# Attention scores for the row maxima made a pair of heads at a time instead of four, in a fused three-layer conditioned transformer kernel

## The chip, the cores and the metric

The kernel runs on one core of one Trainium2 chip. The metric is device time in microseconds, from the first to the last instruction of the program, as a median of several executions. One execution was also taken with the hardware profiler, and all rows below are from that one.

## What is computed

The input is `x` of 32 batch items, each 256 tokens by 288 features, with a condition vector per item. Three transformer layers follow one another, and a rotation at the end. Cut to what matters here, a layer is

```python
xn   = ln(x) * (1 + sc_msa) + sh_msa
q, k, v = split(xn @ w_qkv + b_qkv)           # 16 heads of 18 features
q, k = normalised per head (layers 0 and 2 only)
attn = softmax(q @ k.T * 18**-0.5)            # 256 x 256 for each head
x    = x + g_msa * ((attn @ v) @ w_proj + b_proj)
xn2  = ln(x) * (1 + sc_mlp) + sh_mlp
x    = x + g_mlp * (gelu(xn2 @ w1 + b1) @ w2 + b2)   # 288 -> 1152 -> 288
# behind layer 2: x_rot = x + (z R - z) U.T, z = x U, R a 64 x 64 rotation per item
```

## The kernel before, in words

All activations of one batch item are in SBUF as 2 tiles of 128 tokens. A preamble makes the modulation vectors and the rotations. Then each layer is a loop over the 32 items, and the loop is pipelined by hand: one pass of it is a **slot**, `slot(a, m, d, p, nxt)`, in which five items are at different stages. `nxt` is normalised and put through the query-key-value product (`A_qkv`, six products `f` = 0 to 5), `p` has its queries and keys turned and the maxima of its scores taken, `a` goes through softmax, the product with V and the projection, `m` through the MLP, and `d` through the last part of the down projection. In layer 2, `d` also goes through the rotation (`R_turn`, `R_z`, `R_y`, `R_out`, `R_x3`). Each engine has its own instruction list for a slot, written out in an order chosen by hand, and semaphores tie the lists together. An engine works through its list strictly in that order, so a wait holds up all that stands behind it.

**Scores and maxima.** Queries and keys lie with four heads on 128 partitions, 32 partitions to a head (`SLOT = 32`), so a score product contracts over 32 partitions and four of them can sit side by side in TensorE's array. The PSUM tensor `S` has four banks, one to a head. `A_scores(n, g)` on TensorE (L1105) makes the scores of quad `g` (heads 4g to 4g+3): for each of two tiles of queries, four matmuls of 32x256. `A_max(n, p)` on VectorE (L869) reduces the two banks of pair `p` to maxima, eight of them per item. Quad `g` may start when both maxima of quad `g-1` are taken. When all eight are, `A_negmax` (L876) writes the negated maxima to `nm4`, `A_turn_max` (L1113) turns them on TensorE, and `A_scoresT` (L1133), in the next slot, makes the transposed scores once more with the maxima subtracted, four matmuls deep, for the exponential `A_exp` (L627).

**Around it, in the same slot.** The MLP's up projection is `M_up(m, f)` for `f` = 2, 3, 4 (L1185), on two PSUM banks in turn. ScalarE evacuates it by `M_gelu(m, f)` (L575) into `hf`, two buffers in turn, GpSimd rounds it (`M_hh`, L504), and VectorE takes the remainder (`M_hl`, L860). `M_gelu(m, f)` for `f` >= 2 waits for `M_hl(m, f-2)`, which frees its buffer. Behind `M_gelu(m, 4)` ScalarE's list has `load_table` (L619) and then the evacuations of `A_qkv` (L596). `A_qkv(n, f)` for `f` >= 2 waits on TensorE for the evacuation of `A_qkv(n, f-2)`; `A_qkv(n, 0)` waits for the first operation of `A_x1` (L916), which is VectorE's residual step of item `a` behind the projection `A_proj`. `M_down(m, 0, lo, hi)`, called as `down0` (L1224), is the down projection for the first 128 tokens. In layer 2 it starts once `M_gelu(m, 4)` is done.

**Layer 2's rotation.** `R_out` (L1261) writes two banks of `S` once the maxima of pairs 0 to 6 are taken, `R_x3` (L936) adds them on VectorE behind `A_negmax`, and SyncE's list has the store of item `d` behind that and, behind the store, the load of the next item into `xld` (`load_x`). `A_stats` (L752) on VectorE waits for that load. The chain goes on over normalisation (L776 to L845) to the turn of queries and keys on TensorE (`A_turn_qk`, L1083).

Of the kernel before, what the change touches and what calls it, by code (L numbers as in the profile page):

```python
# [44 lines left out]

PER_RUN = dict(
    a_x=16, a_g=16, a_st=1, a_ve=1, a_rs=1, a_xn=2, a_xT=2, a_xf=3, a_xh=2, a_xl=1, a_qkv=6, a_qkvd=6,
    a_sq=1, a_hs=1, a_nrm=1, a_v=2, a_T=4, a_qhi=2, a_khi=2, a_qlo=2, a_klo=2, a_S=8, a_mx=8,
    a_nm=1, a_nmT=1, a_nmc=1, a_ex=8, a_pv=4, a_o=2, a_oT=2, a_on=4, a_nT=2, a_oh=2, a_ol=2,
    a_pr=2, a_prd=2, a_xa=16, a_x1=2, a_warm=2,  # L50
    m_g=16, m_bn=2, m_st=1, m_ve=1, m_rs=1, m_xn=2, m_gb=1, m_xb=1, m_xT=2, m_xf=3, m_xh=3, m_xl=1, m_h=5,
# [10 lines left out]
def build(nc, t):  # L62
    with ExitStack() as ctx:
# [239 lines left out]
        for layer in range(LAYERS):  # L303
# [44 lines left out]
            with ExitStack() as lc:  # L348
# [191 lines left out]
                def _(act):  # L540
# [80 lines left out]
                    def A_exp(n, p, g, h):  # L621
                        if g == 1 and h == 0 and p is not None and eps is not None:
                            wait(act, "a_hs", qk_run(p), 1)
                        if g >= 2:
                            wait(act, "a_pv", n, g - 1)
                        wait(act, "a_S", n, QUADS + g + 1)
                        act.activation(pT[:, g % 2, 2 * h:2 * h + 2, :], S[:, 2 * h:2 * h + 2, :], ACT.Exp, scale=float(HD) ** -0.5).then_inc(s["a_ex"], 1)  # L627

                    def A_ohi(n):
# [95 lines left out]
                def _(dve):  # L725
# [136 lines left out]
                                          ALU.subtract).then_inc(s["m_hl"], 1)  # L862

                    def A_max(n, p):
                        wait(dve, "a_S", n, p // 2 + 1)
                        if p == 0:
                            wait(dve, "a_nm", n, 0)
                        r = 2 * (p % 2)
                        dve.tensor_reduce(mx[:, p, :, :], S[:, r:r + 2, :].rearrange("p a (t k) -> p a t k", t=NT),  # L869
                                          AX.X, ALU.max).then_inc(s["a_mx"], 1)  # L870
# [67 lines left out]
                    def slot(a, m, d, p, nxt):  # L938
                        if a is not None:
                            done = [(min(a + k, last) if isinstance(a, int) else a + k) - first for k in (2, 1, 0)] + [a - 2 - first if d is not None else 0]  # L940
                        elif m is not None or d is not None:
                            done = B, B, B, (B - 2 if m is not None else B - 1)
                        else:
                            done = (0 if p is None else 1), 0, 0, 0
                        state["from"] = base + done[0] * STEPS_X + done[1] * STEPS_P + done[2] * STEPS_A + done[3] * STEPS_M
                        state["k"] = 0
                        if p is not None and a is None and layer == 0:
                            dve.wait_ge(set_done, 14)
                        if a is not None and m is None:
                            low_m_mix(dve, layer)  # L950
                        if m is not None:
                            M_stats(m)
                        if nxt is not None:
                            A_stats(nxt)
                        if p is not None and eps is not None:
                            A_heads_sum(p)
                        if nxt is not None:
                            A_norm(nxt)
                            if a is None and p is None:
                                parameters()  # L960
                                if layer == 0:
                                    low_a(dve, layer)
                        if m is not None:
                            if isinstance(m, int) and m == first:
                                dve.wait_ge(v_lo, NCH * (layer + 1))
                        if d is not None and rot:
                            M_x2(d, 0)
                        if m is not None:
                            M_norm(m)
                        if d is not None and not rot:  # L970
                            M_x2(d, 0)
                        if p is not None and eps is not None:
                            A_heads_rstd(p)
                        if d is not None and rot:
                            M_x2(d, 1)
                        if p is not None and eps is not None:
                            A_heads_norm(p, None)
                        if d is not None and not rot:
                            M_x2(d, 1)
                        if nxt is not None:  # L980
                            A_xl(nxt)
                        if a is not None:
                            A_oraw(a, 0)
                            A_oraw(a, 1)
                        if m is not None:
                            M_xl(m)
                        if a is not None:
                            A_out(a)
                        if p is not None:
                            A_lo(p, 0)  # L990
                            A_lo(p, 1)
                            A_max(p, 0)
                            A_max(p, 1)
                        if a is not None:
                            A_olo(a)
                        if m is not None:
                            M_hl(m, 0)
                        if p is not None:
                            A_max(p, 2)
                            A_max(p, 3)  # L1000
                        if m is not None:
                            M_hl(m, 1)
                            M_hl(m, 2)
                        if a is not None:
                            A_x1(a)
                        if p is not None:
                            A_max(p, 4)
                            A_max(p, 5)
                        if m is not None:
                            M_hl(m, 3)  # L1010
                            M_hl(m, 4)
                        if p is not None:
                            A_max(p, 6)
                            A_max(p, 7)
                            A_negmax(p)
                        if d is not None and rot:
                            R_x3(d)
                        if a is None and m is not None and layer < LAYERS - 1:
                            wait(dve, "a_pr", last, 0)
                            low_a(dve, layer + 1)  # L1020
                        assert state["k"] == STEPS_X * (nxt is not None) + STEPS_P * (p is not None) + STEPS_A * (a is not None) + STEPS_M * (d is not None)
# [5 lines left out]
                def _(pe):  # L1027
# [64 lines left out]
                            A_turn_quads(S[:, 2 * f, :], qs, f).then_inc(s["a_T"], 1)  # L1092
                            A_turn_quads(S[:, 2 * f + 1, :], ks, f).then_inc(s["a_T"], 1)

                    def A_scores(n, g):

                        if g == 0:
                            wait(pe, "a_qlo", n, 2)
                            wait(pe, "a_klo", n, 2)
                        else:  # L1100
                            wait(pe, "a_mx", n, 2 * g)
                        for i in range(NT):
                            for a in range(4):
                                rows = slice(SLOT * a, SLOT * (a + 1))
                                op = pe.matmul(S[:, a, i * T:(i + 1) * T], qT[rows, 0, g, i * P:(i + 1) * P], kT[rows, 0, g, :],  # L1105
                                               start=True, stop=True)
                        op.then_inc(s["a_S"], 1)

# [154 lines left out]
                    def slot(a, m, d, p, nxt):  # L1263
# [61 lines left out]
                        if a is not None:  # L1325
                            A_turn_n(a)
                        score(0)
                        up(2)
                        up(3)
                        score(1)  # L1330
                        if a is not None:
                            A_proj(a)
                        up(4)
                        score(2)
                        if nxt is not None and p is None:
                            pe.wait_ge(w_lo, NCH * (layer + 1))
                        turns = rot and d is not None
# [2 lines left out]
                        qkv(0)  # L1340
                        if turns:
                            R_turn(d, 1, m)
                        down0(0, 8)
                        qkv(1)
                        if turns:
                            R_z(d)
                        qkv(2)
                        if turns:
                            R_y(d)
                        down0(8, 16)  # L1350
                        score(3)
                        qkv(3)
                        qkv(4)
                        if turns:
                            R_out(d, p)
                        down0(16, 27)
                        if p is not None:
                            A_turn_max(p)
                        qkv(5)

                    slots(pe, slot)
# [443 lines left out]
```

## Time and profile before

| | us |
|---|---|
| median of 3 runs | 4818.21 |
| lowest, highest | 4814.98, 4821.86 |
| profiled execution, whole time | 4821.86 |
| profiled execution, span from first to last instruction | 4820.1 |
| TensorE busy (share of the span) | 4250.8 (88%) |
| VectorE busy | 3660.6 (76%) |
| ScalarE busy | 2302.1 (48%) |
| GpSimd busy | 1114.8 (23%) |
| mean granted TensorE clock, of full speed | 0.943 |

In the rows, PE is TensorE's matmuls, PEld its weight loads, DVE VectorE, ACT ScalarE, POOL GpSimd, SP SyncE. A time is in us unless marked ns; L1105 is line 1105 of the kernel. Busy shares are averages over stages with different limits.

### The profile page before, as it was taken

The numbers are of one execution on the slowest core, as the hardware profiler recorded it, in microseconds if no ns is written. First come the engines' busy times: TensorE is split into PE (matmuls) and PEld (weight loads), VectorE is DVE, ScalarE is ACT, GpSimd is POOL, SyncE is SP. The second block draws the span as 40 slices with busy tenths as digits, with TensorE's granted clock in tenths as the row PEclk, the third lists the DMA queues.
The fourth block names the chain that finished last, engine by engine and source line by source line (L and its number), as shares of the span: only waits on it lengthen the run. The fifth ranks groups of instructions, "written<-read, shape, count | busy, mean of one in ns | idle before, by whom it ended". The sixth has DMA issues, their size and how long they took to land. (4 is left out here: it accounts for less than half of the span.)

```text
span 4820.1 us, 124616 instructions
## 1 busy us (share of the span) xinstructions
PE 4250.8 (88%) x46073; PEld 3595.5 (75%) x46073; DVE 3660.6 (76%) x7659; ACT 2302.1 (48%) x3894; POOL 1114.8 (23%) x2045
## 2 busy tenths in 40 slices
PE   6754899999999977999999999949989989898998
PEld 4543788888888865888888888737777777777776
DVE  5665889999888845777777777658778787877874
ACT  1212555555555534555555555435454444545443
POOL 1002222222222222222222222212222222222211
PEclk7576999999999988999999999979999999999998
DMA  3001111111111111111111111110010100001000
GB/s 76 21 0 52 32 29 29 29 29 29 29 29 29 27 54 30 30 29 29 29 29 29 29 29 29 37 43 24 20 30 20 28 21 28 21 20 30 20 26 18
DMA packets 122230, 141.59 MB, mean 29 GB/s; under 512 B 14446, under 2 KB 117780, under 8 KB 122112
## 3 DMA queue, kind: packets, MB, share of 16 engines
q1 hardware_dynamic: 121968, 139.75, 10.6%
q8 instruction: 80, 1.31, 0.1%
q14 instruction: 38, 0.31, 0.0%
q10 hardware_dynamic: 144, 0.22, 0.0%
HBM read 110.87 MB, written 29.06 MB: 29 GB/s over the span
## 5 line engine op out<-in xcount | busy, mean ns | idle before, releaser
L869 DVE TENSOR_REDUCE mx<-S 128x4 f32<-128x1024 f32 x768 | 902.7, 1217 | 190.3 <-PE S L1105 187.4
L627 ACT ACTIVATE pT<-S 128x1024 f32<-128x1024 f32 x768 | 745.3, 1023 | 363.2 <-PE S L1133 358.9
L575 ACT ACTIVATE hf<-M 128x512 f32<-128x512 f32 (+1 forms) x480 | 266.2, 555 | 841.8 <-DVE hl L860 597.1
L504 POOL TENSOR_SCALAR hh<-hf 128x512 fp32r<-128x512 f32 (+1 forms) x480 | 286.8, 602 | 1037.2 <-ACT hf L575 1016.4
L1133 PE MATMUL S<-qT,kT 32*128 32x256 f32 x9216 | 427.3, 296 | 65.6 <-ACT pT L627 62.8
L1146 PE MATMUL A<-pT,V 128*32 128x256 f32 x6144 | 416.0, 389 | 26.6 <-ACT pT L627 26.6
L1133 PEld LDWEIGHTS S<-qT,kT 32*128 32x128 f32 x9216 | 330.3, 186 | 138.8 <-ACT pT L627 90.3
L1185 PE MATMUL M<-xh,w_hi 128*128 128x256 f32 x1728 | 365.9, 293 | 3.5 <-POOL xh L480 3.5
L1224 PE MATMUL M<-w_lo,hh 128*128 128x288 f32 x1728 | 351.6, 304 | 0.0
L1185 PE MATMUL M<-xh,w_lo 128*128 128x256 f32 x1728 | 345.0, 281 | 0.0
L1185 PE MATMUL M<-xl,w_hi 128*128 128x256 f32 x1728 | 341.1, 281 | 0.2 <-DVE xm L792 0.2
L1040 PE MATMUL A<-wqkv_hi,xh 128*128 128x288 f32 x1152 | 281.7, 326 | 61.7 <-DVE x L916 54.0
L1224 PE MATMUL M<-w_hi,hh 128*128 128x288 f32 x1728 | 307.4, 304 | 25.3 <-ACT hf L575 24.2
L860 DVE TENSOR_TENSOR hl<-hf,hh 128x512 fp32r<-128x512 f32 (+1 forms) x480 | 295.5, 648 | 25.9 <-POOL hh L504 23.0
L1224 PEld LDWEIGHTS M<-w_lo,hh 128*128 128x128 f32 x1728 | 263.7, 189 | 38.9 <-issue 38.6
L1224 PEld LDWEIGHTS M<-w_hi,hh 128*128 128x128 f32 x1728 | 249.9, 190 | 46.5 <-ACT hf L575 32.5
L1185 PEld LDWEIGHTS M<-xh,w_hi 128*128 128x128 f32 x1728 | 270.1, 191 | 17.0 <-ACT hf L552 4.2
L1224 PE MATMUL M<-w_hi,hl 128*128 128x288 f32 x1728 | 278.5, 300 | 3.4 <-DVE hl L860 3.4
L1146 PEld LDWEIGHTS A<-pT,V 128*32 128x32 f32 x6144 | 161.2, 110 | 158.4 <-ACT pT L627 51.6
L1185 PEld LDWEIGHTS M<-xh,w_lo 128*128 128x128 f32 x1728 | 266.2, 189 | 0.0
L1185 PEld LDWEIGHTS M<-xl,w_hi 128*128 128x128 f32 x1728 | 265.4, 189 | 0.9 <-DVE xm L792 0.8
L1046 PE MATMUL M<-ident,xn 128*128 128x128 f32 (+1 forms) x1152 | 189.7, 288 | 82.8 <-DVE xn L777 65.9
(231 smaller groups left out, 9800.8 us busy)
## 6 DMA issues: line engine op xcount, KB each, us to landing
mid<-xbo SPq DMA_DIRECT2D x64, 288.0 KB, 3.2
xld<-mid SPq DMA_DIRECT2D x64, 288.0 KB, 3.0
xa<-mid SPq DMA_DIRECT2D x64, 288.0 KB, 3.6
gA<-gates SPq DMA_DIRECT2D x96, 144.0 KB, 3.3
gM<-gates SPq DMA_DIRECT2D x96, 144.0 KB, 3.0
xld<-in_x_dram SPq DMA_DIRECT2D x32, 288.0 KB, 3.5
xa<-in_x_dram SPq DMA_DIRECT2D x32, 288.0 KB, 3.5
out_dram<-xbo SPq DMA_DIRECT2D x32, 288.0 KB, 2.2
```

The source lines that it names most:

```text
L504: pool.tensor_scalar(hh[:, 2 * f:2 * f + m, :].rearrange("p m c -> p (m c)"), hf[:, f % 2, 0:m * T], 1.0, 0.0, ALU.mult, ALU.add).then_inc ...
L575: act.activation(hf[:, f % 2, 0:c], MBANK[f % 2][:, 0:c], ACT.Gelu if rot else ACT.Gelu_apprx_tanh).then_inc(s["m_hf"], 1)
L627: act.activation(pT[:, g % 2, 2 * h:2 * h + 2, :], S[:, 2 * h:2 * h + 2, :], ACT.Exp, scale=float(HD) ** -0.5).then_inc(s["a_ex"], 1)
L860: dve.tensor_tensor(hl[:, 2 * f:2 * f + m, :].rearrange("p m c -> p (m c)"), hf[:, f % 2, 0:m * T], hh[:, 2 * f:2 * f + m, :].rearrange("p ...
L869: dve.tensor_reduce(mx[:, p, :, :], S[:, r:r + 2, :].rearrange("p a (t k) -> p a t k", t=NT), AX.X, ALU.max).then_inc(s["a_mx"], 1)
L1040: op = pe.matmul(out, of[:, i * P:(i + 1) * P], by[:, columns], start=(j == 0), stop=(j == len(terms) - 1))
L1046: return pe.transpose(bank[0:KP if c == FULL else P, (c % 2) * T + i * P:(c % 2) * T + (i + 1) * P], of, ident[:, :])
L1133: op = pe.matmul(S[:, a, i * T:(i + 1) * T], keys, queries, start=(j == 0), stop=(j == 3))
L1146: op = pe.matmul(ABANK[g // 2][32 * a:32 * a + 32, (g % 2) * T:(g % 2 + 1) * T], V[:, i, 4 * g + a, :], pT[:, g % 2, a, i * T:(i + 1) * T] ...
L1185: op = pe.matmul(MBANK[f % 2][:, i * T:(i + 1) * T], by[:, m * P:(m + 1) * P], of, start=(j == 0), stop=(j == len(every) - 1))
L1224: op = pe.matmul(MBANK[i if rot else 1 - i][:, 0:D], x[:, k, i * P:(i + 1) * P], wt[:, k, :], start=(z == 0), stop=(z == 3 * FM - 1))
```

## The change

Scores are made for a pair of heads at a time: `A_scores(n, p)` issues four matmuls (two tiles of queries, two heads) instead of eight, eight times per item instead of four. Pairs use two banks of `S` in turn, so pair `p` waits only for the maxima of pair `p-2`. VectorE's maxima and the other steps around them stand in a new order, and so do TensorE's products between the scores. The semaphore `a_S` counts 12 per item instead of 8.

```diff
-    ... a_S=8, a_mx=8,
+    ... a_S=12, a_mx=8,
...
-                        wait(act, "a_S", n, QUADS + g + 1)        # A_exp
+                        wait(act, "a_S", n, PAIRS + g + 1)
...
-                        wait(dve, "a_S", n, p // 2 + 1)           # A_max
+                        wait(dve, "a_S", n, p + 1)
...
@@ VectorE's slot
                             A_lo(p, 0)
                             A_lo(p, 1)
                             A_max(p, 0)
-                            A_max(p, 1)
                             A_olo(a)
                             M_hl(m, 0)
+                            A_max(p, 1)
+                            M_hl(m, 1)
                             A_max(p, 2)
                             A_max(p, 3)
-                            M_hl(m, 1)
-                            M_hl(m, 2)
                             A_x1(a)
+                            M_hl(m, 2)
                             A_max(p, 4)
+                            M_hl(m, 3)
                             A_max(p, 5)
-                            M_hl(m, 3)
+                            A_max(p, 6)
                             M_hl(m, 4)
-                            A_max(p, 6)
                             A_max(p, 7)
                             A_negmax(p)
...
-                    def A_scores(n, g):
-                        if g == 0:
-                            wait(pe, "a_qlo", n, 2)
-                            wait(pe, "a_klo", n, 2)
+                    def A_scores(n, p):
+                        if p < 2:
+                            wait(pe, "a_qlo", n, p + 1)
+                            wait(pe, "a_klo", n, p + 1)
                         else:
-                            wait(pe, "a_mx", n, 2 * g)
+                            wait(pe, "a_mx", n, p - 1)
                         for i in range(NT):
-                            for a in range(4):
-                                rows = slice(SLOT * a, SLOT * (a + 1))
-                                op = pe.matmul(S[:, a, i * T:(i + 1) * T], qT[rows, 0, g, i * P:(i + 1) * P], kT[rows, 0, g, :],
+                            for a in range(2):
+                                r = 2 * (p % 2) + a
+                                rows = slice(SLOT * r, SLOT * (r + 1))
+                                op = pe.matmul(S[:, r, i * T:(i + 1) * T], qT[rows, 0, p // 2, i * P:(i + 1) * P], kT[rows, 0, p // 2, :],
                                                start=True, stop=True)
                         op.then_inc(s["a_S"], 1)
...
@@ TensorE's slot
                         score(0)
+                        score(1)
                         up(2)
-                        up(3)
-                        score(1)
+                        score(2)
                         A_proj(a)
+                        score(3)
+                        up(3)
+                        score(4)
                         up(4)
-                        score(2)
+                        score(5)
                         R_turn(d, 0, m)
                         qkv(0)
                         R_turn(d, 1, m)
-                        down0(0, 8)
                         qkv(1)
                         R_z(d)
-                        qkv(2)
+                        down0(0, 8)
+                        score(6)
                         R_y(d)
+                        qkv(2)
+                        score(7)
+                        qkv(3)
                         down0(8, 16)
-                        score(3)
-                        qkv(3)
-                        qkv(4)
                         R_out(d, p)
-                        down0(16, 27)
+                        qkv(4)
                         A_turn_max(p)
+                        down0(16, 27)
                         qkv(5)
```

(The tests for items that are absent at the ends of a layer are left out of the two slots. The `R_` steps are there in layer 2 alone.)

## Rows read from the trace of the kernel before

**Rows 1.** busy time by engine in layers 1 and 2, and the granted clock (stretch, length, busy us).
```profile
1754.00:3130.00 1376.00, 1275.70 (x14145) 1104.65 (x14145) 961.78 (x1802) 705.63 (x1169) 349.92 (x649) 0.97 0.11 32
3130.00:4735.00 1605.00, 1396.20 (x14214) 1155.99 (x14214) 1256.46 (x2555) 771.34 (x1287) 358.72 (x626) 0.96 0.09 25
```

**Rows 2.** what TensorE waited for in layer 2's full slots: us, times, longest.
```profile
PE S L1083 <- DVE ks L845: 58.2, 26, 2.3
PE M L1224 <- ACT hf L575: 19.3, 26, 0.7
...
PE M L1238 <- ACT hf L575: 16.4, 26, 0.6
```

**Rows 3.** TensorE in order of time, one slot of layer 1 (start, us).
```profile
2501.55 0.51 PE L1105 MATMUL S<-kT,qT 32*128 32x256 f32 x8
...
2510.24 0.53 PE L1040 MATMUL A<-wqkv_hi,xh 128*128 128x288 f32 x2 [0.91 <-DVE x L916]
...
2513.26 0.43 PE L1040 MATMUL A<-wqkv_hi,xh 128*128 128x288 f32 x2
...
2515.12 0.29 PE L1224 MATMUL M<-w_lo,hh 128*128 128x288 f32 x1
...
2516.16 0.43 PE L1040 MATMUL A<-wqkv_lo,xh 128*128 128x288 f32 x2
2516.43 0.43 PE L1040 MATMUL A<-wqkv_hi,xl 128*128 128x288 f32 x2
...
2520.47 0.62 PE L1133 MATMUL S<-qT,kT 32*128 32x256 f32 x12
```

**Rows 4.** the same, cut to the first 0.03 us of one `A_scores`.
```profile
2508.82 0.39 PE L1105 MATMUL S<-kT,qT 32*128 32x256 f32 x4
```

**Rows 5.** VectorE in order of time, the same slot.
```profile
2502.10 2.36 DVE L869 TENSOR_REDUCE mx<-S 128x4 f32<-128x1024 f32 x2 [0.70 <-PE S L1105]
...
2508.53 1.28 DVE L860 TENSOR_TENSOR hl<-hf,hh 128x512 fp32r<-128x512 f32 x2
2509.73 0.45 DVE L916 TENSOR_TENSOR x<-A,gA 128x288 f32<-128x288 f32 x1
...
2512.87 2.34 DVE L869 TENSOR_REDUCE mx<-S 128x4 f32<-128x1024 f32 x2
...
2518.44 0.23 DVE L876 TENSOR_SCALAR nm<-mx 128x128 f32<-128x128 f32 x1
...
2558.74 0.23 DVE L876 TENSOR_SCALAR nm<-mx 128x128 f32<-128x128 f32 x1
```

**Rows 6.** ScalarE in order of time, the same slot.
```profile
2509.30 0.99 ACT L575 ACTIVATE hf<-M 128x512 f32<-128x512 f32 x2 [2.38 <-DVE hl L860]
2510.31 1.28 ACT L619 ACT_TABLE_LOAD   x1
...
2511.71 0.40 ACT L596 ACTIVATE qs<-A 128x288 f32<-128x288 f32 x1
```

**Rows 7.** VectorE in order of time, slots of layer 2.
```profile
4040.14 0.23 DVE L876 TENSOR_SCALAR nm<-mx 128x128 f32<-128x128 f32 x1
...
4089.44 0.23 DVE L876 TENSOR_SCALAR nm<-mx 128x128 f32<-128x128 f32 x1
4089.79 0.94 DVE L936 TENSOR_TENSOR xbo<-S,xbo 128x288 f32<-128x288 f32 x2
...
4094.83 0.82 DVE L752 BATCH_NORM_STATS2 stA<-xld 128x6 f32<-128x288 f32 x2 [3.66 <-DMA xld<-mid]
...
4139.48 0.23 DVE L876 TENSOR_SCALAR nm<-mx 128x128 f32<-128x128 f32 x1
```

**Rows 8.** TensorE in order of time, the same stretch.
```profile
4087.97 0.44 PE L1040 MATMUL A<-wqkv_hi,xh 128*128 128x288 f32 x2
...
4089.01 1.24 PE L1261 MATMUL S<-UT,yT 64*128 64x288 f32 x4
```

**Rows 9.** a stretch behind the wait for the turn in layer 2 (columns as in rows 1; PEclk 1.00 is full speed).
```profile
4012.00:4016.00 4.00, 3.95 (x22) 3.55 (x21) 3.24 (x8) 1.99 (x4) 0.00 (x0) 0.57 0.00 0
```

More of the change, by code:

```diff
@@ L47 @@
     a_x=16, a_g=16, a_st=1, a_ve=1, a_rs=1, a_xn=2, a_xT=2, a_xf=3, a_xh=2, a_xl=1, a_qkv=6, a_qkvd=6,
-    a_sq=1, a_hs=1, a_nrm=1, a_v=2, a_T=4, a_qhi=2, a_khi=2, a_qlo=2, a_klo=2, a_S=8, a_mx=8,
+    a_sq=1, a_hs=1, a_nrm=1, a_v=2, a_T=4, a_qhi=2, a_khi=2, a_qlo=2, a_klo=2, a_S=12, a_mx=8,
     a_nm=1, a_nmT=1, a_nmc=1, a_ex=8, a_pv=4, a_o=2, a_oT=2, a_on=4, a_nT=2, a_oh=2, a_ol=2,
@@ L998, in slot @@
                         if p is not None:
-                            A_max(p, 2)
-                            A_max(p, 3)
+                            A_max(p, 1)
                         if m is not None:
                             M_hl(m, 1)
-                            M_hl(m, 2)
+                        if p is not None:
+                            A_max(p, 2)
+                        if p is not None:
+                            A_max(p, 3)
                         if a is not None:
                             A_x1(a)
+                        if m is not None:
+                            M_hl(m, 2)
                         if p is not None:
                             A_max(p, 4)
-                            A_max(p, 5)
                         if m is not None:
                             M_hl(m, 3)
+                        if p is not None:
+                            A_max(p, 5)
+                            A_max(p, 6)
+                        if m is not None:
                             M_hl(m, 4)
                         if p is not None:
-                            A_max(p, 6)
                             A_max(p, 7)
```

## The prediction

> **What bounds the kernel now.** I read the busy table by layer first [rows 1]. In layer 1 TensorE is busy 1276 of 1376 us at 0.97 of full clock, and layer 0 looks the same. In layer 2 it is busy 1396 of 1605. Then I took one slot of layer 1 in order of time. The period, from one negated maximum to the next, is 40.30 us (2518.44 to 2558.74) [rows 5], and TensorE has one real idle place in it: 0.91 us at `A_qkv(0)`, until `A_x1` has read the projection [rows 3]. So layers 0 and 1 are TensorE's. What TensorE gains there or loses is the period's, unless another engine comes to hold it.
>
> Layer 2 is different. TensorE waits 58.2 us in 26 slots (2.24 each) for queries and keys before the turn, 0.74 at `down0` and 0.63 at `R_turn` for the GELU [rows 2]. The ring that sets its period runs from the turn over TensorE's list to `R_out`, over `R_x3`, which ends at 4090.73, over store and load (VectorE stands 3.66 us for the load of `x`, until 4094.83), and over VectorE's normalisation back to the turn [rows 7]. A slot takes 49.30 us or 50.04 (4040.14, 4089.44, 4139.48) [rows 7]. In the long ones the clock falls to 1.2 GHz just behind that wait: 0.57 of full speed over 4 us [rows 9].
>
> **The price of a pair's scores, on TensorE.** A quad is two rounds (tiles of queries) of four matmuls that run side by side. All four of a round have started within 0.03 us, and together they take 0.39 us [rows 4]. What a quad costs the list: from the last product ahead of it (2515.12) to the second couple of products behind it (2516.16) are 1.04 us. Without it there would be one product and one couple, 0.13 + 0.27 (2516.16 to 2516.43). So it costs 0.64 us [rows 3]. A pair also has two rounds, with two matmuls in each, and its second round sits on the same partitions as its first. The trace has no two-head round. From above it costs what a quad costs, 0.64, since the four in a round start together; from below half of that, 0.32. I take 0.62, near the upper end, because a round's length hardly depends on how many share it [rows 4]. Both ends stay for the range.
>
> The Trainium skill ("TensorE: Matmul & The Clock Gate", Part 3: Packing small matmuls — row/col tiling) gives 3.07x for four row tiles packed at 512 columns, so four in a round would cost 1.30 times one. As an estimate from that page, a two-head round would then be up to a quarter cheaper, a pair about 0.5, and the sum would end near 4880 instead of 4920. Rows 4 speak against it.
>
> Eight pairs stand for four quads. Seven stand alone among other products, and `score(1)` follows `score(0)` on other partitions and should add about one round, 0.2. That is 7 x 0.62 + 0.2 = 4.5 us against 4 x 0.64 = 2.6, **+2.0 us** of TensorE per slot.
>
> **Layers 0 and 1.** The wait of 0.91 goes: `A_x1` starts about 0.6 us earlier, and `A_qkv(0)` comes later by up to three more scores. Up to `A_qkv(2)`, at 2513.26 [rows 3], TensorE's own path would be 13.26 - 0.91 + 2.0 = 14.35 (us after 2500). Seven of the eight pairs lie before it.
>
> What is late next is `A_qkv(2)`'s bank. It waits for the evacuation of `A_qkv(0)`, and in ScalarE's list that stands behind `M_gelu(4)` and the table load. `M_gelu(4)` waits for `M_hl(2)`, which the change moves behind `A_x1`. VectorE had four maxima, the two remainders of `o`, `M_hl` 0 to 2 and `A_x1` between 2502.10 and 2512.87 without a gap. `M_hl(2)` ended in it at 2509.73 [rows 5]. The new list has the same pieces with `M_hl(2)` last, so it ends at 12.87. Then, by the present distances [rows 6]: GELU of half width, 0.4, to 13.3; table load and its dummy, 2510.31 to 2511.71, 1.40, to 14.75; evacuation 0.40, to 15.15; `A_qkv(2)` at about 15.2. That is later than TensorE's 14.35, with 0.65 to 0.85 us of a new wait, and later than 13.26 by **1.9 us**. From there to the next slot's first product (13.26 to 20.47 [rows 3]) old and new lists hold the same work, with one score in both. `A_turn_max` now stands ahead of `down0(16, 27)`. `A_negmax` is there in time: from 12.87 VectorE still has four maxima (1.14 each), 1.0 of `M_hl` and the negation, to 18.7, as now [rows 5], and TensorE comes to the turn at 19.8. Behind `M_hl(2)` the lists give VectorE more slack, not less. The removed double dependence between maxima and scores cost nothing here, for TensorE's wait for maxima is covered by the up products.
>
> The delay of 1.9 has bounds: if pairs cost 0.32, VectorE starts 0.25 earlier and the score behind `A_qkv(2)` saves 0.3, so 1.4; if they cost 0.64 and every maximum that now stands alone loses 0.1 to its semaphore, 2.3. About 60 full slots in two layers: 60 x 1.9 = 114, and 4 for the partial slots at the ends: **+118 us** (84 to 142).
>
> **Layer 2.** The new list has, up to `R_out`, all that the old one had except `A_qkv(4)` (4087.97 to 4089.01, 0.96 without its gap [rows 8]). The two GELU waits go, since three more pairs stand ahead of `R_turn`, and `down0(0, 8)` now has `A_qkv(1)` and `R_z` ahead of it too, some 4 us more, while `M_gelu(4)` comes 1.2 to 1.5 later. So `R_out` moves by -0.63 - 0.74 - 0.96 + 2.0 = -0.33. `R_x3`'s second half needs the end of `R_out`, 1.24 behind its start [rows 8], so it ends about **0.4 us** earlier, and so do load, normalisation and turn. At the slot's end TensorE is 2.0 - 1.37 = 0.6 later; that is covered by the 2.24 of idle time before the turn, of which 2.24 - 0.6 - 0.4 = 1.2 stays. 28 full slots: -11 us. With less idle time ahead of the turn some of the long slots (0.74 more, about 14 of them) should keep their clock: -5, between 0 and -10. Bounds: with pairs at 0.32, `R_out` comes 2.3 earlier, -65; with the four extra scores at 0.1 more, 0 or slightly more.
>
> **Sum.** +118 - 11 - 5 = +102 us. The profiled execution took 4821.86 in all and its span is 4820.1; it is 3.65 above the median of the runs, 4818.21. Put on the median: 4920.
>
> **Rivals.**
> 1. *Cheap pairs* (0.32: half of the matmuls, half of the price). For it: half the weights are loaded. Against it: rows 4. It gives +84 in layers 0 and 1, still through ScalarE's table load, and -65 - 5 in layer 2: about 4833. The Trainium skill (same page, The mechanism) has loads of weights pulled ahead where the row groups differ; by that rule `score(1)`, and a pair after its other half, would be cheap.
> 2. *Faster.* The same place, one step on: below about 0.27 us per pair, layer 2's ring gains over 2.5 us a slot and outweighs layers 0 and 1. At 0.2 a pair: +72 and -95, 4795. What decides is the price of a pair, and no row shows one so low.
> 3. *Dear pairs and a late list.* Each change between 32-partition matmuls and full ones could cost 0.85 with its own semaphore waits. Then TensorE reaches `A_qkv(2)` at 15.75 and loses 2.7 a slot, and layer 2's `R_out` comes 1.5 later: +162 + 42, about 5020.
> 4. *The order doesn't bind*: VectorE reaches `M_hl(2)` sooner, the table load is no brake, and TensorE pays only 2.0 - 0.91 = 1.1 a slot: +66 - 16, about 4868.
>
> **Chances.** Forecast 0.68, its own range 4885 to 4950; rival 4 0.10; rival 1 0.08; rival 2 0.05; rival 3 0.09. The predicted time is 4920. The range 4865 to 4955 leaves out rivals 1 and 2 and most of 3. About 0.2% (9.6 us) is what a measurement of this kernel can tell from no change. Rival 1 is near that line, half of it within: faster 0.06, same 0.05, slower 0.89.
>
> **What would show it.** In the profile after: as many matmuls as now, 3072 at the scores' line, with a pair spanning about 0.5 us from first start to last end; in layers 0 and 1 a period near 42.2 instead of 40.3, the idle place at `A_qkv(0)` gone and one of 0.6 to 0.9 us at `A_qkv(2)`, ended by ScalarE's evacuation, `M_gelu(4)` waiting for the remainder behind `A_x1`; in layer 2 a period of about 48.9, TensorE's wait for queries and keys down from 2.24 to 1.2 or 1.5, no GELU waits. The prediction is wrong if a pair spans much less than 0.5 us, or if layers 0 and 1 keep 41 us or less.

## The result, and the profile after

The change made the kernel slower: 4939.52 us (median of 4 runs, 4934.62 to 4951.71) against 4817.52 (4 runs, 4814.98 to 4821.86), ratio 1.0253 with a 95% interval of 1.0238 to 1.0269. That is 122 us; 102 were forecast. The profiled execution has a span of 4936.2 us, 116.1 more than before.

First the page of the kernel after: busy times by engine, the granted clock in 40 slices, and the scores' group.

```profile
PE 4437.6 (90%) x46073; PEld 3707.8 (75%) x46073; DVE 3672.0 (74%) x7659; ACT 2292.4 (46%) x3894; POOL 1147.6 (23%) x2045
...
PEclk9976899999999997999999999987999999999999
...
L1111 PE MATMUL S<-kT,qT 32*128 32x256 f32 x3072 | 361.3, 335 | 49.2 <-DVE mx L869 43.2
```

TensorE is busy 187 us longer, though it issues the same 46073 matmuls, and 3072 of them at the scores' line, now L1111. The mean clock did not fall (0.960 against 0.943), so slower matmuls over the whole kernel are not the reason. VectorE is as busy as before.

Where the time went is read off the distances between the negated maxima (`A_negmax`, one per slot). Each layer has 31 of them; without the first, layer 0 is 75.8 us longer, layer 1 75.9 longer, layer 2 38.2 shorter, and all that lies around them 2.6 longer, 116.1 in all. The busy table by layer, as in [rows 1], has for the stretches of layers 1 and 2:

```profile
1798.00:3242.00 1444.00, 1347.39 (x14112) 1146.75 (x14110) 966.12 (x1797) 697.16 (x1164) 357.31 (x644) 0.97 0.11 30
3242.00:4855.00 1613.00, 1462.17 (x14634) 1203.47 (x14634) 1284.11 (x2600) 787.01 (x1312) 381.34 (x645) 0.97 0.10 26
```

The change thus does two opposite things, as forecast, but both are larger. In layer 1 TensorE's list is the place to look. What it waited for in full slots:

```profile
PE A L1045 <- ACT qs L596: 14.4, 22, 0.7
PE S L1111 <- DVE mx L869: 10.3, 22, 0.5
```

The 0.91 us at `A_qkv(0)` is gone, and two new waits stand there, 0.66 for ScalarE's evacuation and 0.47 for a maximum. One slot of layer 1, TensorE in order of time, answering to [rows 3]:

```profile
2623.65 0.60 PE L1111 MATMUL S<-kT,qT 32*128 32x256 f32 x8
...
2636.42 0.50 PE L1111 MATMUL S<-kT,qT 32*128 32x256 f32 x4 [0.47 <-DVE mx L869]
2637.58 0.53 PE L1045 MATMUL A<-wqkv_hi,xh 128*128 128x288 f32 x2 [0.66 <-ACT qs L596]
...
2638.48 0.29 PE L1045 MATMUL A<-wqkv_mix,xm 98*128 98x288 f32 x1
2638.70 0.50 PE L1111 MATMUL S<-kT,qT 32*128 32x256 f32 x4
...
2639.50 0.43 PE L1045 MATMUL A<-wqkv_lo,xh 128*128 128x288 f32 x2
2639.77 0.43 PE L1045 MATMUL A<-wqkv_hi,xl 128*128 128x288 f32 x2
```

The first line is pairs 0 and 1, back to back: eight matmuls, 0.60 us, where a quad took 0.51 (`score(1)`'s later start accounts for the difference: its first matmul comes 0.10 behind that of `score(0)`, as it needs the last remainder of the keys, which VectorE finished at 2623.61). `score(6)` waits for maximum 4, and `A_qkv(2)` directly behind it for its bank. The other lines price a lone pair as the quad was priced: from the last product ahead (2638.48) to the second couple behind (2639.50) 1.02 us, less 0.13 and 0.27, is 0.62. VectorE in that slot, answering to [rows 5], and ScalarE, answering to [rows 6]:

```profile
2598.20 0.23 DVE L876 TENSOR_SCALAR nm<-mx 128x128 f32<-128x128 f32 x1
...
2624.20 1.22 DVE L869 TENSOR_REDUCE mx<-S 128x4 f32<-128x1024 f32 x1 [0.59 <-PE S L1111]
...
2631.48 0.44 DVE L916 TENSOR_TENSOR x<-A,gA 128x288 f32<-128x288 f32 x1
...
2634.56 0.67 DVE L860 TENSOR_TENSOR hl<-hf,hh 128x512 fp32r<-128x512 f32 x1
...
2640.73 0.23 DVE L876 TENSOR_SCALAR nm<-mx 128x128 f32<-128x128 f32 x1
```

```profile
2635.33 0.38 ACT L575 ACTIVATE hf<-M 128x256 f32<-128x256 f32 x1 [3.74 <-DVE hl L860]
2635.73 1.28 ACT L619 ACT_TABLE_LOAD   x1
...
2637.13 0.39 ACT L596 ACTIVATE qs<-A 128x288 f32<-128x288 f32 x1
```

The chain can be read down these: `A_x1` from 2631.48, `M_hl(2)` at 2634.56 behind it, the GELU at 2635.33, the table load, the evacuation at 2637.13, `A_qkv(2)` at 2637.58. From maximum to maximum the period is 42.53 us (2598.20 to 2640.73), where it was 40.30 [rows 5].

There is a third thing that I had not forecast. In 13 of the 60 slots of layers 0 and 1 the distance is not 42.5 but 44.0. The stretches of one such slot (columns as in rows 1):

```profile
1063.00:1066.00 3.00, 2.55 (x21) 2.27 (x19) 2.90 (x5) 1.41 (x2) 0.76 (x2) 1.00 0.30 55
1066.00:1068.50 2.50, 1.84 (x16) 1.39 (x13) 2.50 (x4) 1.47 (x5) 0.39 (x2) 1.00 0.32 112
1068.50:1072.00 3.50, 3.50 (x16) 3.50 (x17) 2.99 (x10) 1.57 (x2) 0.90 (x2) 0.53 0.00 0
```

Until 1068.5 the clock is at full speed, 2.4 GHz. The wait for the maximum (here 0.45) lies in the first stretch, the one for ScalarE (0.66) in the second, and TensorE is busy 4.39 of these 5.5 us. Behind them come 3.5 us at a mean of 0.53, nearly all at 1.2 GHz. In the kernel before, the clock fell in no full slot of layers 0 and 1.

Layer 2, VectorE and TensorE in order of time, answering to [rows 7, 8], and what TensorE waited for, answering to [rows 2]:

```profile
4131.83 0.23 DVE L876 TENSOR_SCALAR nm<-mx 128x128 f32<-128x128 f32 x1
...
4180.40 0.23 DVE L876 TENSOR_SCALAR nm<-mx 128x128 f32<-128x128 f32 x1
4182.01 0.94 DVE L936 TENSOR_TENSOR xbo<-S,xbo 128x288 f32<-128x288 f32 x2 [1.38 <-PE S L1267]
...
4187.24 0.82 DVE L752 BATCH_NORM_STATS2 stA<-xld 128x6 f32<-128x288 f32 x2 [3.86 <-DMA xld<-mid]
```

```profile
4154.26 0.66 PE L1088 MATMUL S<-ident,qs 128*128 128x128 f32 x4 [1.41 <-DVE ks L845]
...
4176.46 0.50 PE L1111 MATMUL S<-kT,qT 32*128 32x256 f32 x4
4176.90 0.64 PE L1260 MATMUL M<-zT,eb 64*64 64x256 f32 x2
...
4181.22 1.24 PE L1267 MATMUL S<-UT,yT 64*128 64x288 f32 x4
```

```profile
PE S L1088 <- DVE ks L845: 32.6, 25, 1.6
PE A L1162 <- DVE oraw L882: 18.5, 25, 0.7
```

The period is 48.57 (4131.83 to 4180.40), in some slots 48.1, and none takes 50.0 any more. The waits for GELU are gone. `R_x3` no longer follows the negation at once but waits for `R_out`, and the wait ahead of the turn is 1.3 us on average (1.41 or 0.95) instead of 2.24. From the turn (4154.26) to `R_out` (4181.22) are 26.96 us. Before, `R_out` came at 4089.01 [rows 8], 27.83 behind the turn:

```profile
4061.18 0.66 PE L1083 MATMUL S<-ident,qs 128*128 128x128 f32 x4 [2.23 <-DVE ks L845]
```

### The profile page after: what moved, and what is told of

It is laid out like the page before. It is cut to its first block and busy times, and to the rows that moved or that the text cites. A ratio compares the mean times of both kernels' runs of the same rounds, so it can differ in the third digit from the quotient of the medians.

```text
span 4936.2 us, 125360 instructions
## 1 busy us (share of the span) xinstructions
PE 4437.6 (90%) x46073; PEld 3707.8 (75%) x46073; DVE 3672.0 (74%) x7659; ACT 2292.4 (46%) x3894; POOL 1147.6 (23%) x2045
## 5 line engine op out<-in xcount | busy, mean ns | idle before, releaser
L869 DVE TENSOR_REDUCE mx<-S 128x4 f32<-128x1024 f32 x768 | 920.9, 1217 | 105.9 <-PE S L1111 102.8
L1111 PE MATMUL S<-kT,qT 32*128 32x256 f32 x3072 | 361.3, 335 | 49.2 <-DVE mx L869 43.2
L1191 PE MATMUL M<-xh,w_hi 128*128 128x256 f32 x1728 | 382.8, 303 | 3.5 <-POOL xh L480 3.5
L928 DVE TENSOR_TENSOR xbo<-M,gM 128x288 f32<-128x288 f32 x192 | 87.1, 454 | 365.3 <-PE M L1230 353.6
L860 DVE TENSOR_TENSOR hl<-hf,hh 128x512 fp32r<-128x512 f32 (+1 forms) x480 | 330.7, 690 | 25.7 <-POOL hh L504 22.8
L1111 PEld LDWEIGHTS S<-kT,qT 32*128 32x128 f32 x3072 | 219.3, 189 | 164.2 <-DVE mx L869 84.3
L1045 PE MATMUL A<-wqkv_hi,xh 128*128 128x288 f32 x1152 | 295.6, 339 | 46.2 <-ACT qs L596 19.0
```

What stands on the lines that cost most here:

```text
L860: dve.tensor_tensor(hl[:, 2 * f:2 * f + m, :].rearrange("p m c -> p (m c)"), hf[:, f % 2, 0:m * T], hh[:, 2 * f:2 * f + m, :].rearrange("p ...
L928: own(dve.tensor_tensor(xo[:, i, :], MBANK[i if rot else 1 - i][:, 0:D], gM[:, :], ALU.mult))
L1045: op = pe.matmul(out, of[:, i * P:(i + 1) * P], by[:, columns], start=(j == 0), stop=(j == len(terms) - 1))
L1111: op = pe.matmul(S[:, r, i * T:(i + 1) * T], qT[rows, 0, p // 2, i * P:(i + 1) * P], kT[rows, 0, p // 2, :], start=True, stop=True)
L1191: op = pe.matmul(MBANK[f % 2][:, i * T:(i + 1) * T], by[:, m * P:(m + 1) * P], of, start=(j == 0), stop=(j == len(every) - 1))
```

## The experiments

Each kernel ran with the kernel before on the same chip; ratios are to that.

**One: the changed kernel, `M_hl(2)` ahead of `A_x1` again.**

```diff
                             A_max(p, 3)
+                            M_hl(m, 2)
                             A_x1(a)
-                            M_hl(m, 2)
                             A_max(p, 4)
```

> The changed kernel with one step moved: M_hl(2) ahead of A_x1 on VectorE again. Theory A (a third of the loss in layers 0 and 1 is the late GELU, table load and evacuation): the wait of 0.66 us at A_qkv(2) goes, the wait for the maximum ahead of score(6) stays, the period of layers 0 and 1 falls from 42.53 to about 41.9, and with less idle time in one place most of the 44.0 us slots, where the clock fell, go too: 4940 less 0.6 x 60 and up to 23, about 4880 to 4900. Theory B (only the number of score groups on TensorE costs): the other waits take its place, the period stays within 0.2 of 42.5, 4930 to 4940.

Measured: 4873.83 us, ratio 1.0108 (1.0091 to 1.0125), 66 us under the changed kernel. ScalarE and TensorE in a slot of layer 1:

```profile
2583.18 0.38 ACT L575 ACTIVATE hf<-M 128x256 f32<-128x256 f32 x1 [0.83 <-PE M L1191]
2583.58 1.28 ACT L619 ACT_TABLE_LOAD   x1
...
2584.98 0.39 ACT L596 ACTIVATE qs<-A 128x288 f32<-128x288 f32 x1
```

```profile
2584.41 0.30 PE L1045 MATMUL A<-wqkv_mix,xm 98*128 98x288 f32 x1
2584.74 0.54 PE L1045 MATMUL A<-wqkv_hi,xh 128*128 128x288 f32 x2
...
2586.94 0.50 PE L1111 MATMUL S<-kT,qT 32*128 32x256 f32 x4
2587.37 0.54 PE L1045 MATMUL A<-wqkv_hi,xh 128*128 128x288 f32 x2
...
2588.28 0.29 PE L1045 MATMUL A<-wqkv_mix,xm 98*128 98x288 f32 x1
2588.66 0.50 PE L1111 MATMUL S<-kT,qT 32*128 32x256 f32 x4
```

The GELU now starts before `A_x1` is done, the evacuation comes at 2584.98, long before `A_qkv(2)` at 2587.37, and TensorE stands still at neither place. The period is 41.70 in every full slot of both layers; not one takes 44. So the one step's place costs 0.83 x 60 = 50 us, and the falls of the clock, 13 x 1.48 = 19, went with the two waits: together 69, against the 66 measured. What is left, 41.70 against 40.30, is the scores' part and two short waits that the list of waits does not count. `A_qkv(1)` (2584.74) starts 0.33 us behind the product ahead of it, where 0.13 is usual, just behind `A_x1`'s second multiplication (2584.25 to 2584.69); with the slower start behind it that is 0.31. `score(7)` (2588.66) comes 0.16 late, for maximum 5. I had expected the wait at `score(6)` to stay; it went too, as TensorE comes there 0.3 later and maximum 4 is done 0.26 sooner, both counted from the first score.

**Two: the kernel before, `M_hl(2)` behind `A_x1`, scores by quads.**

```diff
                             M_hl(m, 1)
-                            M_hl(m, 2)
                             A_x1(a)
+                            M_hl(m, 2)
```

> The kernel before with one step moved: M_hl(2) behind A_x1, scores still by quads. Theory A: A_qkv(2) is held by the evacuation, 1.9 us late, although TensorE has nothing more to do: the period of layers 0 and 1 goes from 40.3 to about 42.2, layer 2 gains 0.9 us a slot by the later down0, 4818 + 117 + 25 = about 4960, more if the clock falls in the new idle place. Theory B: no change beyond 0.3 us a slot, 4818 to 4840.

Measured: 4995.74 us, ratio 1.0370 (1.0352 to 1.0387). VectorE's `M_hl(2)` and TensorE's `A_qkv(2)` in a slot of layer 1:

```profile
2672.10 0.67 DVE L860 TENSOR_TENSOR hl<-hf,hh 128x512 fp32r<-128x512 f32 x1
```

```profile
2675.12 0.54 PE L1041 MATMUL A<-wqkv_hi,xh 128*128 128x288 f32 x2 [2.16 <-ACT qs L596]
```

The step alone costs more than the whole change: 155 us in layers 0 and 1, where the change costs 152, and 22 in layer 2. TensorE waits 2.16 us in one piece; in the changed kernel the extra pairs filled most of that. The slots take 42.2 to 43.6 us, 42.94 on average over layer 1; 42.2 was expected without falls of the clock. The clock falls in 18 of 29 full slots of layer 1, and the other 11 take 42.2 to 42.8. Layer 2 is 50.0 to 50.8.

**Three: the lists and quads of before in layers 0 and 1, those of after in layer 2.**

```diff
+                        if rot:
+                            ...                   # the changed lists, A_scores by pairs
+                        else:
+                            ...                   # the lists of before, A_scores by quads
```

> The lists and quads of before in layers 0 and 1, the lists and pairs of after in layer 2. If the layers don't act on one another: layers 0 and 1 keep 40.3 us a slot, layer 2 keeps 48.1 to 48.6 instead of 49.3 to 50.0, so 4818 - 38 = 4780, faster than both. If layer 2's gain came from the slower layers ahead of it, about 4818.

Measured: 4777.28 us, ratio 0.9913 (0.9896 to 0.9929). The layers add up: layers 0 and 1 keep 40.3 us a slot and the full slots of layer 2 take 48.05 to 48.57, but for one of 50.00. This version beats both kernels.

**Four: the kernel before, each quad as two pairs directly behind one another.**

```diff
-                            for a in range(4):
+                            for a in range(2 * b, 2 * b + 2):     # inside "for b in range(2)", ahead of i
...
-                        op.then_inc(s["a_S"], 1)      # once per quad
+                        op.then_inc(s["a_S"], 1)      # once per pair
...
-                        wait(dve, "a_S", n, p // 2 + 1)
+                        wait(dve, "a_S", n, p + 1)
```

> The kernel before with each quad issued and signalled as two pairs, one directly behind the other, at the old places. Theory C (what a score group costs is mostly the change from full products to 32-partition ones and back): four changes a slot as before, each about 0.1 us longer, part of it given back since VectorE starts on the first pair sooner: +0.0 to +0.4 us a slot, 4810 to 4845. Theory D (a pair costs like a quad wherever it stands, 0.5 or more): +2 us a slot in layers 0 and 1, about 4940.

Measured: 4810.94 us, ratio 0.9985 (0.9975 to 0.9994), not slower. One group of eight matmuls in layer 1:

```profile
2501.10 0.52 PE L1106 MATMUL S<-kT,qT 32*128 32x256 f32 x8
```

From first start to last end they take 0.52 us, as against 0.51 for a quad. Four of the eight start within 0.02 us and the other four 0.22 later, again within 0.02, as in a quad: two pairs on different partitions, one directly behind the other, run side by side. Eight pairs at four places cost nothing in the period (40.27 to 40.31 us). So what costs is the number of places at which the list goes from full products to 32-partition ones and back, not the number of pairs.

**Five: experiment three, and in layers 0 and 1 `M_hl(2)` behind the first multiplication of `A_x1`, `score(3)` behind `qkv(3)`.**

```diff
                             x1[:, i, :] = ABANK[i] * gA      # in A_x1
+                            if i == 0: M_hl(m, 2)
...
-                            score(3)
                             qkv(3)
+                            score(3)
```

> The by-layer kernel, and in layers 0 and 1 M_hl(2) set behind the first multiplication of A_x1 (so that A_qkv(0) is freed 0.6 us sooner while the GELU is only 1.1 us later), with score(3) behind qkv(3). If TensorE's one wait, 0.91 us at A_qkv(0), is what can still be had in these layers: 40.30 falls to 39.7 to 40.0, 4777 less 18 to 36, 4741 to 4759. Rival: the later GELU holds A_qkv(2), or the later last scores hold the turn of the maxima, and the period stays at 40.2 to 40.6, 4770 to 4795.

Measured: 4785.55 us, ratio 0.9932 (0.9919 to 0.9946), 8 us worse than experiment three. The rival held: TensorE in a slot of layer 1, and VectorE at maxima 6 and 7:

```profile
2555.90 0.54 PE L1077 MATMUL A<-wqkv_hi,xh 128*128 128x288 f32 x2 [0.31 <-DVE x L916]
...
2565.53 0.44 PE L1165 MATMUL S<-ident,nm 128*128 128x128 f32 x2
```

```profile
2562.85 2.36 DVE L869 TENSOR_REDUCE mx<-S 128x4 f32<-128x1024 f32 x2 [0.45 <-PE S L1157]
```

The wait at `A_qkv(0)` fell from 0.91 to 0.31, but maxima 6 and 7 now wait 0.45 for the later scores, and the turn (2565.53) comes just behind the negation at 2565.24. The period is 40.4.

**Six: experiment three, layer 2's pairs two by two at four places.**

```diff
                             up(2)
-                            score(2)
                             A_proj(a)
+                            score(2)
                             score(3)
                             up(3)
-                            score(4)
                             up(4)
+                            score(4)
                             score(5)
...
                             down0(0, 8)
-                            score(6)
                             R_y(d)
                             qkv(2)
+                            score(6)
                             score(7)
```

> The by-layer kernel with layer 2's pairs issued two by two at four places (0 and 1, 2 and 3, 4 and 5, 6 and 7) instead of at seven; signals, waits and VectorE's list stay. If each place costs TensorE 0.64 us and a second pair at the same place 0.1: 3 x 0.5 = 1.6 us less on TensorE per slot of layer 2. R_out and with it the next load come up to 1 us earlier, period 47.3 to 47.8 instead of 48.05 to 48.57, 4777 less 14 to 30. Rival: spreading the pairs is what lets VectorE run ahead; grouped, maxima 6 and 7 come late and the period stays or rises, 4777 to 4800.

Measured: 4760.43 us, ratio 0.9881 (0.9866 to 0.9896), 17 us under experiment three. VectorE's negation in two slots of layer 2:

```profile
4105.84 0.23 DVE L876 TENSOR_SCALAR nm<-mx 128x128 f32<-128x128 f32 x1
...
4153.87 0.23 DVE L876 TENSOR_SCALAR nm<-mx 128x128 f32<-128x128 f32 x1
```

48.03 here, 47.5 in others. Three places fewer give 0.5 us of period. The rival, that spreading is what helps, falls.

**Seven: the kernel before, quads and all of VectorE's list as they were; in layer 2 `score(3)` ahead of `down0(8, 16)`, `R_out` ahead of `qkv(4)`.**

```diff
+                            score(3)                  # layer 2 only
                             down0(8, 16)
-                            score(3)
                             qkv(3)
+                            R_out(d, p)
                             qkv(4)
-                            R_out(d, p)
```

> The kernel before with quads and all of VectorE's list as it was, and two products moved in layer 2 alone: score(3) ahead of down0(8, 16), R_out ahead of qkv(4). If layer 2's gain comes from the last scores and R_out standing earlier in TensorE's list, not from pairs: R_x3 ends about 1.0 us earlier (4040.4 where it was 4041.4), 49.7 falls to 48.7 or less, 4818 - 28 = 4790, down to 4780 if the long slots go. Rival: the gain needs pairs (VectorE's free run over the maxima), then 4810 to 4818.

Measured: 4778.05 us, ratio 0.9912 (0.9897 to 0.9927), the same as experiment three. VectorE in layer 2:

```profile
4110.57 2.36 DVE L869 TENSOR_REDUCE mx<-S 128x4 f32<-128x1024 f32 x2 [2.23 <-PE S L1105]
4112.96 0.23 DVE L876 TENSOR_SCALAR nm<-mx 128x128 f32<-128x128 f32 x1
4113.42 0.94 DVE L936 TENSOR_TENSOR xbo<-S,xbo 128x288 f32<-128x288 f32 x2 [0.23 <-PE S L1261]
...
4161.38 0.23 DVE L876 TENSOR_SCALAR nm<-mx 128x128 f32<-128x128 f32 x1
```

The period is 48.42 (4112.96 to 4161.38), in some slots 48.0. Two products moved, not one pair, give all that layer 2 had won.

**Eight: experiment six, and in layers 0 and 1 adjacent pairs and the split of experiment five, with `score(3)` left at its place.** The edits are those of four, five and six.

> The grouped kernel (layer 2's pairs at four places), and in layers 0 and 1 adjacent pairs as in the adjacent-pairs kernel and M_hl(2) behind the first multiplication of A_x1, with score(3) left at its place. If what held the split kernel was the later start of maximum 6 (0.45 us of wait) and the turn behind it: 40.30 falls to 40.1 to 40.2 us a slot, 4760 less 6 to 12, 4748 to 4754. If the second multiplication, now behind M_hl(2), holds A_qkv(1) for all that was won: 40.3, about 4760.

Measured: 4754.27 us, ratio 0.9857 (0.9841 to 0.9874), the fastest of all. Two negations in layer 1:

```profile
2512.01 0.23 DVE L876 TENSOR_SCALAR nm<-mx 128x128 f32<-128x128 f32 x1
...
2552.20 0.23 DVE L876 TENSOR_SCALAR nm<-mx 128x128 f32<-128x128 f32 x1
```

40.19 us, where the kernel before had 40.30.

## Why the prediction came out as it did

The time lay in the range and the direction and both layers' signs were right. By steps:

- *The price of a pair.* Taken as 0.62; measured 0.62 for the lone one shown (0.61 to 0.66 at the others of its slot, 0.44 in one case of layer 2, see below), and for two in one place 0.60 from first start to last end, 0.09 more than a quad, or 0.52 in experiment four, where nothing had to be waited for. Right. That a two-head round is as long as a four-head one was an argument, as rows 4 show four heads alone; the pair's four matmuls span 0.50 us, the quad's eight 0.51.

  The estimate of about 0.5 from the Trainium skill ("TensorE: Matmul & The Clock Gate", Part 3: Packing small matmuls — row/col tiling) did not come true here: its two-head round was to be up to a quarter cheaper, and the trace has 0.62 for a pair against 0.64 for a quad.
- *TensorE's list, +2.0 in layers 0 and 1.* Experiment one, in which no long wait is left, has 1.40 more in period and lost the 0.91: +2.3. Three places more than before, at a little over 0.6 each, are 1.9. The first place costs no more with two pairs than with a quad: from the turn ahead of it (2622.90, before 2500.70) to the next product (2624.18, before 2501.98) is 1.28 us in both, since `score(0)` no longer waits for the last remainders and starts 0.1 sooner. The rest is the two short waits of experiment one, 0.31 and 0.16. So the 2.0 was near, but 0.2 for `score(1)` was too much, and the waits had been put at nothing.
- *What is late next.* The chain `A_x1`, `M_hl(2)`, GELU, table load, evacuation, `A_qkv(2)` is what the profile shows. Experiments one and two show it as cause, once by taking it out and once by putting it in alone. The wait was to be 0.65 to 0.85 and is 0.66, but this agreement is luck. TensorE had already been held for 0.47 at `score(6)`, a wait that I had put at nothing: the engine is there at 2635.95, and maximum 4 is done at 2636.37. Without that it would have stood 1.13 at `A_qkv(2)`.
- *The size of the delay, 1.9.* Measured 2.23. From the turn ahead of the first score (2500.70 and 2622.90) `A_qkv(2)` comes 2.12 later, and 0.1 is added behind it. From the first maximum to `M_hl(2)`'s GELU I had 10.8 us, and it takes 11.13 (2624.20 to 2635.33). Half of the 0.36 is in VectorE's list: I had moved `M_hl(0)` and `M_hl(1)` with the durations that they had; at their new places they are 0.1 to 0.15 longer, while GpSimd is at work beside them (its residual until 2626.74, its rounding from 2628.14 to 2628.76). That the two are connected I did not test. The other half is the hand-over, which I had put at nothing: VectorE's next step starts at 2635.15, but `M_hl(2)` ends at 2635.23 and the GELU starts at 2635.33.
- *Missing: the clock in layers 0 and 1.* This was no step of the sum. It is 19 of the 34 us by which these two layers exceed the 118.
- *Layer 2, -11 - 5.* The ring was right, the term mis-sized: -38. `R_out` comes 0.87 earlier after the turn, not 0.33. By the start times, the scores cost 1.7 there instead of 2.0: the first place costs no more with two pairs, and `score(6)`, which stands directly ahead of `R_y`, adds 0.44 (4176.46 to 4176.90), as `R_y` is a product on 64 partitions and had a change of kind in front of it already. The two GELU waits gave back 1.6 instead of 1.37: `R_turn` now starts 0.44 behind the score ahead of it instead of 1.13, and behind its last part 0.9 are saved. And all of the long slots went, not some: 15 slots x 0.74 = 11 us rather than 5. Another 4 us is the last, partial slot (44.69 against 48.36). Experiment seven adds what I hadn't seen: the pairs gave this layer nothing; the earlier last score and `R_out` did, with both GELU waits still there (15.5 us and 13.1 us in 21 slots, 0.74 and 0.62 each).
- *Rivals.* Cheap pairs and the faster case fall with the price of a lone pair; that a pair directly behind its other half is cheap, as rival 1 says, is what experiment four shows. Dear pairs fall too (0.62, not 0.85). That the order doesn't bind falls with experiment two.

The errors of layers 0 and 1 (+34) and of layer 2 (-22) partly cancel, so the sum of +102 against +122 looks better than its parts: the total is near by luck, the directions are not.

## What to carry to other kernels

On a list that the engine works through in order, count the places at which small-tile products interrupt full ones, not the matmuls: here a place cost about 0.6 us, whether it held four matmuls or eight. When a remainder or a copy is moved behind longer work, follow the buffer that it frees through the other engines' lists to the end; here it went over a GELU and a table load back to TensorE, and alone, with the falls of the clock that it brought, it was worth 3.7%. And test a change in each stage by itself: this one lost 152 us in two layers and won 38 in the third, and the winning part needed only two moved products.

## What was not expected of the hardware

In the profiled execution of the changed kernel, waits of 0.47 and 0.66 us stand 0.5 us apart in every full slot of layers 0 and 1, in a list otherwise full. Behind them the granted clock fell to 1.2 GHz, 0.53 of full speed over 3.5 us, in 13 of 60 slots, at 1.48 us each. Why in these and not in the others, which have the same waits, is open. In experiment one, with the same products and neither wait, it fell in no full slot of these layers.

In layer 2 the clock fell in 15 of 26 full slots before, behind waits ahead of the turn of 2.2 to 2.3 us, at 0.74 us each. In the changed kernel these waits are 0.9 to 1.7 us, and it fell in none. In experiments one and three, with the same list for layer 2, it fell in one slot each, and there the wait was 2.59 and 2.22. That the shorter wait is the reason is read from these slots together; no run changes that wait alone.
